# Four steps moved in the engines' orders, and epsilon added from a tile, in a two-layer transformer kernel

## The diff under test

The four lists below are the only places of ORDER that differ; steps that stand elsewhere are unmoved (the rest of the diff there is line breaks). Beside them, eps reads its constant from a tile that VectorE fills at the start, with a tensor_tensor in place of a tensor_scalar.

```diff
 "dve":
-  router:0.0 max:27 router:0.1 max:28 take_turn:21 rec:31
+  router:0.0 max:27 router:0.1 take_turn:21 max:28 rec:31
...
-  router:0.7 hidden:2 hidden:5 take_turn:30 cw_split:0.0 cw_split:0.1 rec:29 cw_split:0.2
+  router:0.7 rec:29 hidden:2 hidden:5 take_turn:30 cw_split:0.0 cw_split:0.1 cw_split:0.2
...
-  weigh:20 weigh:21 weigh:19 hidden:23 add:5 stats:7 eps:7 hidden:22 norm:7
+  weigh:20 weigh:21 weigh:19 add:5 stats:7 eps:7 hidden:23 hidden:22 norm:7
 "pool":
-  scale:22 scale:23 const:3 b_low:2.0 pow:2 scale:20 scale:25 scale:21 scale:24 scale:28
-  scale:31 scale:27 scale:30 scale:26 scale:29 b_low:2.1
+  scale:22 scale:23 const:3 pow:2 scale:20 scale:25 scale:21 scale:24 scale:28
+  scale:31 scale:27 scale:30 scale:26 scale:29 b_low:2.0 b_low:2.1
...
+        eps_tile = sb("eps_tile", [P, TILES])
...
+        eps_known = sem("eps_known")
...
         def _(eng):
             links = [0]
+            eng.memset(eps_tile[:, :], EPS).then_inc(eps_known, 1)
...
             def plus_eps(stage):
                 eng.wait_ge(stats_done, COUNT["stats", stage])
-                eng.tensor_scalar(var[:, stage % 2, :], moments[:, stage % 2, :, 1], EPS, None, ALU.add)\
+                eng.wait_ge(eps_known, 1)
+                eng.tensor_tensor(var[:, stage % 2, :], moments[:, stage % 2, :, 1], eps_tile[:, :], ALU.add)\
                    .then_inc(eps_done, 1)
```

More of the change, by code:

```diff
@@ L45 @@
         turn:1=0 v:6=1 qk:9=6 turn:5=5 qk:8=4 qk:10=0 turn:4=3 turn:7=7 turn:6=2 av:0=1 scores:6=4,7 scores:7=2,3
[L46 to L73, removed]
+        scores:8=5,1 scores:9=7,6 turn:8=3 turn:11=2 qk:12=0 turn:10=3 av:2=4 av:1=6 av:3=7 turn:13=4 turn:9=5 qk:11=2
+        out:0=6 out:3 out:1 turn:12=5 v:5=7 turn:15=3 out:2 turn:14=0 scores:11=4,1 scores:12=5,2 scores:10=0,7 av:5=4
@@ new lines @@
+        av:6=3 av:7=1 av:4=7 turn:18=3 out:5 turn:16=4 turn:17=0 out:6 out:7 turn:19=7 out:4 turn:22=1 qk:15=5 qk:13=2
+        v:7=6 turn:23=7 qk:14=5 v:4=3 x_t:2=1 turn:20=6 scores:15=2,0 scores:13=7,4 scores:14=1,5 turn:21=3 logits:0=0
+        gate_up:1=6 gate_up:2=2 av:9=5 av:11=7 av:10=4 av:8=0 turn:25=1 gate_up:4=3 gate_up:3=5 turn:24=6 gate_up:5=1
+        gate_up:0=7 gate_up:6=0 gate_up:7=4 turn:27=6 turn:30=7 out:10=5 out:8 turn:26=2 turn:28=1 out:11 out:9
+        turn:29=7 turn:31=2 cw_t:0=6 av:12=3 av:15=2 av:13=6 av:14=7 out:12 spread:5=4 spread:3=3 spread:4=1 out:13
@@ new lines @@
+        out:15 out:14 spread:8=0 gate_up:8=6 spread:2=7 spread:6=2 spread:7=3 down:0=1 down:4 down:5 spread:1=4 down:3
+        down:2 down:1 x_t:3=5 down:6 down:7 down:8 gate_up:9=7 logits:1=2 gate_up:11=4 gate_up:10=3 gate_up:14=6
+        gate_up:13=0 gate_up:15=5 x_t:4=1 gate_up:12=2 gate_up:17=7 cw_t:1=3 gate_up:16=4 spread:10=0 qk:17=1
+        spread:11=3 spread:15=5 spread:13=2 qk:16=0 spread:12=6 qk:18=5 v:8=3 scores:17=2,1 scores:16=7,0 scores:18=3,5
+        qk:20=4 spread:17=1 qk:19=6 down:10=0 down:11 spread:16=1 down:15 down:13 spread:14=7 down:17 scores:19=6,4
@@ new lines @@
+        scores:20=2,7 turn:32=1 qk:21=5 down:14 down:9 down:16 down:12 turn:34=3 turn:35=6 turn:33=2 qk:23=1 v:11=0
+        qk:22=4 turn:37=5 x_t:5=7 v:10=6 scores:21=0,3 scores:22=4,2 turn:36=6 v:9=5 qk:25=7 qk:26=3 turn:38=0 qk:24=5
+        v:15=1 turn:39=4 scores:23=0,6 scores:24=5,2 av:17=7 av:18=3 av:16=7 turn:43=4 turn:41=0 qk:27=7 turn:45=3
+        v:12=1 turn:40=0 turn:44=3 scores:26=6,7 scores:25=0,2 scores:27=4,5 av:20=1 av:19=3 turn:42=7 turn:47=6
+        qk:29=1 qk:28=2 turn:46=7 qk:30=0 v:14=6 v:13=5 turn:50=7 av:23=4 av:21=3 av:22=2 scores:28=1,0 scores:29=5,4
@@ new lines @@
+        turn:54=3 turn:51=2 turn:48=6 out:21=7 qk:31=3 out:16 out:19 turn:49=6 turn:55=1 out:23 out:18 out:17 out:22
+        turn:53=4 out:20 turn:52=6 scores:31=3,5 scores:30=2,0 av:25=1 av:26=4 av:24=7 av:27=6 x_t:6=2 turn:57=0
+        turn:59=4 turn:58=3 turn:60=6 logits:2=2 gate_up:19=5 gate_up:23=4 turn:61=0 gate_up:18=2 turn:63=6 turn:62=3
+        turn:56=0 gate_up:20=7 av:30=1 av:29=6 av:31=0 av:28=3 cw_t:2=5 gate_up:21=2 out:24=0 out:30 out:25 out:31
+        out:27 spread:21=1 spread:19=3 spread:20=5 spread:23=6 out:28 out:26 spread:22=7 out:29 gate_up:24=2
@@ new lines @@
+        gate_up:22=5 gate_up:26=1 gate_up:25=3 down:21=4 spread:26=0 x_t:7=5 down:18 spread:25=2 spread:24=6 down:19
+        logits:3=5 gate_up:27=6 gate_up:28=1 gate_up:30=7 down:20 gate_up:29=3 down:24 down:22 gate_up:32=5
+        gate_up:31=2 cw_t:3=0 down:25 gate_up:33=1 down:26 spread:29=6 spread:31=3 down:23 spread:30=7 spread:28=0
+        spread:33=2 down:27=1 gate_up:35=7 down:30 spread:35=0 gate_up:34=4 spread:32=6 spread:34=5 down:31 down:33
+        down:29 down:32 down:28 down:34 down:35""",
@@ L77 @@
         qk_hi:7 take_v:6 qk_hi:8 exp:10 exp:9 heads:0 qk_hi:9 e_hi:1 e_hi:4 qk_hi:10 exp:13 exp:15 exp:14 heads:2
[L78 to L91, removed]
+        exp:12 heads:1 exp:18 heads:3 qk_hi:12 b_hi:2.0 exp:19 exp:17 qk_hi:11 b_hi:1.0 take_v:5 e_hi:2 exp:16 b_hi:1.1
@@ new lines @@
+        e_hi:3 exp:22 heads:6 heads:5 heads:4 exp:23 heads:7 b_hi:0.1 e_hi:0 exp:25 exp:20 qk_hi:15 exp:21 take_v:7
+        qk_hi:13 b_hi:2.1 x_hi:2 qk_hi:14 take_v:4 b_hi:0.0 exp:24 exp:30 exp:31 exp:26 silu:1 exp:28 exp:27 heads:9
+        router_exp:0 exp:29 heads:11 heads:8 heads:10 silu:3 silu:0 silu:2 silu:5 silu:7 silu:4 take_cw:0 heads:12
+        silu:6 heads:13 heads:14 heads:15 silu:8 x_hi:3 silu:9 router_exp:1 silu:10 silu:11 silu:13 silu:12 x_hi:4
+        silu:15 take_cw:1 silu:14 silu:16 qk_hi:17 silu:17 qk_hi:16 qk_hi:18 take_v:8 exp:35 exp:33 qk_hi:20 qk_hi:19
@@ new lines @@
+        exp:32 exp:34 exp:37 exp:36 exp:38 exp:40 exp:39 qk_hi:21 exp:41 qk_hi:23 take_v:11 qk_hi:22 x_hi:5 take_v:10
+        exp:43 exp:42 take_v:9 exp:44 qk_hi:25 qk_hi:24 exp:45 qk_hi:26 heads:17 exp:46 heads:16 heads:18 take_v:15
+        qk_hi:27 exp:47 exp:49 exp:48 take_v:12 exp:53 exp:52 heads:20 exp:51 exp:50 exp:55 qk_hi:29 exp:54 qk_hi:28
+        heads:19 qk_hi:30 gelu:2.1 take_v:13 heads:23 heads:21 heads:22 take_v:14 gelu:2.0 gelu:2.3 gelu:2.2 exp:56
+        qk_hi:31 exp:59 exp:58 exp:57 exp:60 exp:61 heads:26 exp:62 x_hi:6 heads:27 exp:63 router_exp:2 silu:19
@@ L92 @@
+        gelu:3.1 heads:24 heads:25 silu:18 heads:31 gelu:3.0 heads:30 gelu:3.3 heads:28 take_cw:2 silu:21 silu:20
+        heads:29 gelu:3.2 silu:23 silu:22 silu:24 silu:25 x_hi:7 silu:26 silu:27 router_exp:3 silu:28 silu:30 silu:29
+        silu:32 take_cw:3 silu:31 silu:33 silu:35 silu:34""",
     "dve": """
@@ L97 @@
         take_turn:11 rec:14 rec:12 take_turn:9 take_turn:10 take_turn:13 max:17 e_lo:1 rec:19 take_turn:12 rec:18
[L98 to L115, removed]
-        take_turn:48 max:58 take_turn:49 qk_lo:31 rec:59 take_turn:51 take_turn:55 take_turn:53 add:4 take_turn:52
@@ L117 @@
-        rec:58 stats:6 eps:6 max:60 max:61 norm:6 rec:60 rec:57 max:63 max:62 rec:61 x_lo:6 rec:56 rec:62
-        take_turn:59 take_turn:57 router:2.0 router:2.1 rec:63 router:2.2 take_turn:60 take_turn:58 router:2.3
-        take_turn:61 router:2.4 take_turn:63 router:2.5 router:2.6 take_turn:56 router:2.7 take_turn:62 hidden:19
-        cw_split:2.0 hidden:18 cw_split:2.1 cw_split:2.2 hidden:20 hidden:21 weigh:20 weigh:21 weigh:19 hidden:23
-        add:5 stats:7 eps:7 hidden:22 norm:7 hidden:24 weigh:23 x_lo:7 weigh:24 hidden:26 router:3.0 weigh:22
@@ L122 @@
-        hidden:25 router:3.1 weigh:25 weigh:26 router:3.2 router:3.3 router:3.4 hidden:28 hidden:27 router:3.5
-        router:3.6 router:3.7 cw_split:3.1 hidden:29 cw_split:3.0 cw_split:3.2 hidden:30 hidden:31 hidden:33 weigh:30
-        weigh:28 add:6 weigh:29 hidden:32 weigh:33 weigh:31 hidden:35 weigh:35 weigh:32 hidden:34 weigh:34 add:7""",
+        rec:17 take_turn:14 max:22 take_turn:15 e_lo:4 rec:16 max:23 max:21 e_lo:3 rec:22 max:20 b_lo:1.0 e_lo:2 rec:23
+        max:24 max:25 add:0 take_turn:19 stats:2 rec:20 eps:2 take_turn:18 rec:25 take_turn:22 norm:2 take_turn:17
@@ new lines @@
+        take_turn:23 rec:21 take_turn:16 x_lo:2 e_lo:0 max:31 take_turn:20 max:30 max:29 max:26 router:0.0 max:27
+        router:0.1 take_turn:21 max:28 rec:31 rec:24 rec:28 rec:26 b_lo:1.1 hidden:1 router:0.2 take_turn:25 router:0.3
+        router:0.4 router:0.5 router:0.6 rec:30 rec:27 take_turn:24 hidden:0 hidden:3 router:0.7 rec:29 hidden:2
+        hidden:5 take_turn:30 cw_split:0.0 cw_split:0.1 cw_split:0.2 b_lo:0.0 take_turn:26 take_turn:27 hidden:4
+        take_turn:31 take_turn:29 hidden:7 take_turn:28 hidden:6 weigh:3 weigh:4 weigh:5 add:1 stats:3 eps:3 weigh:2
@@ new lines @@
+        weigh:6 weigh:1 norm:3 weigh:7 hidden:8 weigh:8 x_lo:3 add:2 stats:4 router:1.0 router:1.1 hidden:9 eps:4
+        router:1.2 router:1.3 router:1.4 router:1.5 hidden:10 norm:4 hidden:11 router:1.6 router:1.7 cw_split:1.0
+        cw_split:1.1 hidden:13 cw_split:1.2 b_lo:0.1 x_lo:4 hidden:15 hidden:12 weigh:10 hidden:14 weigh:15 weigh:11
```

(21 more changed lines are left out.)

## What the kernel has to compute

```python
x = x + attn_a(layernorm(x), w_q, w_k, w_v, w_o)          # causal, 16 heads of 64
x = x + ffn(layernorm(x), Wr, Wg, Wu, Wd, Sg, Su, Sd)
x = x + attn_b(layernorm(x), Wq, Wk, Wv, Wpost)           # h + P, GELU between, no mask
x = x + ffn(layernorm(x), Wr, Wg, Wu, Wd, Sg, Su, Sd)

def layernorm(x):   # eps = 1e-5, no weights
    return (x - mean(x)) / sqrt(var(x) + eps)
def attn(x):        # per head, s = 256, d = 128
    p = softmax(q @ k.T / 8)
    return concat(p @ v) @ w_o
def ffn(x):         # 16 experts of 64, the best 2 weighted by their softmax, one shared expert of 128
    return sum_e c_e * (silu(x @ Wg_e) * (x @ Wu_e)) @ Wd_e + (silu(x @ Sg) * (x @ Su)) @ Sd
```

## Where the time went without the edit

| | |
|---|---|
| time of three runs | 194.27 us median, 193.84 to 196.77 |
| the profiled execution, slowest core's span | 192.2 us |
| spans of the other cores | 190.8 to 191.8 us |
| busy TensorE matmul, weight load | 186.2 us (97%), 166.2 us (86%) |
| busy VectorE, ScalarE, GpSimd | 151.4 us (79%), 132.3 us (69%), 81.1 us (42%) |
| chain that ended last | TensorE 79%, no visible wait 9%, VectorE 5%, GpSimd 3% |
| granted TensorE clock | 1.000 (0.999 on the slowest core) |

### One profiled run, no edit

How to read it: one execution, slowest core, us unless ns; L and a number is a source line. 1 busy time by engine, 2 the same in 40 slices (tenths; PEclk the granted TensorE clock), 3 DMA queues, 4 the chain that set the end, 5 groups by cost and what they waited for, 6 DMA issues and landing times.

```text
span 192.2 us, 5041 instructions; the slowest of 8 cores (190.8 to 192.2 us)
## 1 busy us (share of the span) xinstructions
PE 186.2 (97%) x1637; PEld 166.2 (86%) x1637; DVE 151.4 (79%) x536; ACT 132.3 (69%) x424; POOL 81.1 (42%) x122
## 2 busy tenths in 40 slices
PE   6999999999999989999999999999999999999994
PEld 6888897897968988999999988788799697999994
DVE  0369878879998795789999898897499889478681
ACT  3289999999987934024799867799986672853320
POOL 5104776688971862110028265737912780010000
PEclk9999999999999999999999999999999999999999
DMA  5903094370000000000000000000000000000010
GB/s 142 209 31 107 18 334 105 131 232 6 0 2 3 0 0 5 0 3 0 0 3 2 5 0 0 3 0 0 3 2 3 2 0 3 0 3 0 2 30 28
DMA packets 2617, 6.82 MB, mean 35 GB/s; under 512 B 416, under 2 KB 928, under 8 KB 2464
## 3 DMA queue, kind: packets, MB, share of 16 engines
q1 hardware_dynamic: 2160, 5.71, 10.2%
q10 hardware_dynamic: 432, 0.79, 1.6%
HBM read 6.23 MB, written 0.26 MB: 34 GB/s over the span
## 4 chain that ended last, share of the span: by engine, by line
PE 79%; issue 9%; DVE 5%; POOL 3%; ACT 1%; POOLq 0%; DVEq 0%
PE bank L682 13%; PE bank L721 12%; PE bank L694 11%; PE bank L708 10%; PE bank L613 9%; PE bank L615 8%; PE bank L614 8%; PE bank L610 4%; POOL probs L483 3%; PE bank L659 2%; PE bank L773 2%; DVE probs_t L888 1%; PE bank L635 1%; DVE xn L845 1%; ACT probs L555 1%
## 5 line engine op out<-in xcount | busy, mean ns | idle before, releaser
L483 POOL TENSOR_TENSOR probs<-probs,rec 128x512 f32<-128x512 f32 x32 | 32.5, 1040 | 31.2 <-DVE rec L881 31.1
L488 POOL TENSOR_TENSOR probs<-probs,rec 128x128 f32<-128x128 f32 x64 | 33.4, 551 | 26.0 <-DVE rec L881 25.9
L888 DVE COPY probs_t<-bank 128x384 f32<-128x384 f32 (+1 forms) x64 | 38.3, 615 | 5.4 <-PE bank L694 5.3
L555 ACT ACTIVATE probs<-bank,negmax 128x256 f32<-128x256 f32 x64 | 29.7, 485 | 5.9 <-DVE negmax L866 5.2
L694 PE MATMUL bank<-ident,probs 128*128 128x128 f32 x224 | 32.2, 276 | 0.5 <-DVE probs_t L888 0.5
L555 ACT ACTIVATE probs<-probs,negmax 128x128 f32<-128x128 f32 x64 | 28.4, 453 | 1.4 <-DVE negmax L874 1.4
L694 PEld LDWEIGHTS bank<-ident,probs 128*128 128x128 f32 x224 | 25.2, 141 | 4.5 <-issue 1.7
L708 PE MATMUL bank<-probs_t,values 128*64 128x256 f32 (+1 forms) x256 | 26.6, 357 | 0.1
L595 ACT ACTIVATE silu_s<-bank 128x256 f32<-128x256 f32 x31 | 11.4, 384 | 20.1 <-DVE raw_e L977 11.3
L708 PEld LDWEIGHTS bank<-probs_t,values 128*64 128x64 f32 x256 | 16.8, 137 | 8.2 <-issue 1.2
L866 DVE TENSOR_REDUCE negmax<-bank 128x2 f32<-128x512 f32 x32 | 20.8, 679 | 2.5 <-PE bank L682 2.5
(11 more groups left out here) (109 smaller groups left out, 446.7 us busy)
## 6 DMA issues: line engine op xcount, KB each, us to landing
raw_w<-in_attn_b SPq DMA_DIRECT2D x3, 512.0 KB, 5.3
raw_e<-in_experts SPq DMA_DIRECT2D x1, 1152.0 KB, 6.3
raw_w<-in_attn_a ACTq DMA_DIRECT2D x3, 256.0 KB, 6.6
raw_w<-in_attn_a SPq DMA_DIRECT2D x3, 256.0 KB, 8.0
raw_e<-in_experts SPq DMA_DIRECT2D x1, 576.0 KB, 5.5
raw_o<-in_attn_a SPq DMA_DIRECT2D x1, 512.0 KB, 4.2
raw_o<-in_attn_b SPq DMA_DIRECT2D x1, 512.0 KB, 6.3
x<-in_x SPq DMA_DIRECT2D x2, 128.0 KB, 6.3
```

What stands on the lines that cost most here:

```text
L483: last = eng.tensor_tensor(probs[:, h % PROBS, :, :], probs[:, h % PROBS, :, :], rec[:, h % PROBS, :].unsqueeze(2).to_broadcast([P, TILES, ...
L488: last = eng.tensor_tensor(part, part, rec[:, h % PROBS, t:t + 1].to_broadcast([P, (t + 1) * P]), ALU.mult)
L555: last = eng.activation(probs[:, h % PROBS, t, 0:keys], scored, ACT.Exp, scale=-1.0 if causal else 1.0, bias=negmax[:, h % PROBS, t:t + 1] ...
L888: eng.tensor_copy(probs_t[:, h % TURNS, 0:cols], bank_of("turn", h)[:, 0:cols]).then_inc(turn_taken, 1)
```

## Measured

The edit cost 0.67% of the run time.

The changed kernel took 196.25 us (median of 22 runs, 194.85 to 214.71) against 194.31 us for the kernel before; the ratio is 1.0067, with a 95% interval of 1.0037 to 1.0097. The profiled execution took 194.85 us, with spans of 191.9 to 193.0 us. So a gain of 0.6% was forecast, and a loss of 0.67% came.

What follows compares the result with a forecast made beforehand. TensorE was taken to bound the kernel, busy for 186.2 of 192.2 us; gains of 0.4, 0.1, 0.5 and 0.25 us sum to 1.25 us, some 0.1 us perhaps returning as waits, giving 193.1 us, between 192.5 and 193.9.

Steps and rivals of the forecast that it cites:

- First gap: TensorE idle 0.47 us at 54.63 us, waiting for the second normalised input; moving a split and a tile operand gain 0.4 us.
- Second gap: TensorE idle 0.14 us at 61.64 us in the chain of waits; a copy before one head's maxima gains 0.1 us.
- Third gap: TensorE idle 0.51 us at 72.00 us; head 29's earlier reciprocals let GpSimd's last scaling end near 70.4, gaining 0.5 us.
- Fourth gap: TensorE idle 0.26 us at 172.90 us; the addition no longer waits behind a product, normalisation 0.5 us earlier, gaining 0.25 us.
- until the second layer: The time the prediction allowed for the split that follows GpSimd's last scaling, in the third gap's step.
- Some 0.1 us may come back as new waits: Allowance set against the summed gains of 1.25 us, for new waits after the four gaps close.
- The strongest way to slower: Maxima and exponentials 0.55 us later hold GpSimd's scalings and the turns; gaps return larger, for 194.9 us.

## Looking back

### Why the prediction was wrong

The main cause of the loss of 0.67%: two weight splits on GpSimd, 2.56 us in all, came to run beside two small subtractions of the router on VectorE. Each of these took 1.15 to 1.18 us in place of 0.19; the copy of a turned head behind them came later, and TensorE, which bounds the kernel, stood for 1.98 us. With the splits started after the subtractions and everything else left as changed, the subtractions took 0.19 us, TensorE stood for at most 0.03 us between 70 and 80 us, and the stretch between TensorE's first and last transposition of a normalised input, the measure that compares cores best, fell from 165.4 to 163.5 us. The kernel before had 165.2 us. The 165.4 us are those of the cores that kept the full clock, so the wait by itself little more than ate up the gains (0.2 us of loss). On the four cores whose clock fell after it the stretch was 167.1 us, 1.9 us more than before, and the slowest core makes the time.

- That TensorE bounds the kernel and that only its gaps count was right.
- First gap, 0.47 us, closed by taking a split away from ahead of the third root: right. TensorE waited for no normalised input any more. The tile of epsilon had no part in it, though: beside a split the addition from a tile took 0.96 us, as long as the one with a constant, and with no split beside it the one with a constant took 0.15 us. Moving the split did it alone.
- Second gap, 0.14 us, closed by copying a turn before a head's maxima: right; TensorE was busy for all of 50 to 65 us on the slowest core.
- Third gap, 0.51 us, closed by the earlier reciprocals of head 29: right for that turn, which waited for nothing. Putting the reciprocals back made the stretch 0.5 us longer than with the splits started later. But in the changed kernel the next turn waited 1.98 us.
- Fourth gap, 0.26 us, closed by the earlier addition: right, the wait for the eighth input is gone.
- The step that failed is that the splits behind the last scaling had "until the second layer". That is their deadline. It leaves out what they hold up where they run. The earlier reciprocals ended the scaling at 68.02 us, and so brought both splits to 67.98 us, onto the subtractions; the kernel before had its second one from 71.82 us, beside copies from PSUM. The kernel before had shown the cost, an addition of 0.96 us (median 0.17) beside a split of 1.28; it was used for the place the split left and not for the place it went to.
- The end of that scaling was also put too late. It was forecast at 70.4 us, when the kernel before had just ended the subtractions (70.42 us); in the changed kernel the splits behind it began 0.24 us before the first of the two. Some 0.5 us of this is the scaling itself. In the kernel before the last two scaling instructions took 1.50 us, beside a weight subtraction of VectorE with two operands in SBUF; in the changed kernel eight in a row, with no such subtraction beside them, took 3.85 us, or 0.96 us for two. That GpSimd was the one held up there is argued from these rows; no run tests it by itself. VectorE in the kernel before, core 7, beside the scaling from 70.36 to 71.86 us:

```profile
70.23 0.19 DVE L963 TENSOR_TENSOR cw_parts<-prob_r,cw_parts 128x32 fp32r<-128x32 f32 x1
70.34 0.68 DVE L811 SCALAR_TENSOR_TENSOR w_lo<-raw_w,w_hi 128x512 fp32r<-128x512 f32 x1
```

- Both moves are needed together. With the reciprocals back, no subtraction was long and the stretch was 164.0 us; with one of the splits back at its old place, one was long, TensorE waited 0.99 us there and 0.5 us in the first gap, and the stretch was 165.2 us. The two moves alone, put on the kernel before, gave both long subtractions again and a wait of 1.73 us.
- "Some 0.1 us may come back as new waits" was mis-sized: 1.98 us of new wait came back, and 1.7 us more on four of the eight cores, where TensorE's clock went from 1.00 to as low as 0.50 after it. They took 4.50 us for 32 matmuls that took 2.82 us at full clock. A fall of the clock was in no step of the prediction.
- Without the overlap the moves are worth 1.7 us by the stretch (165.2 to 163.5), more than the 1.25 us summed. The closed gaps make up 1.38 us of it; the last 0.3 us was not traced.
- The strongest way to slower was put at later maxima and exponentials. They were innocent: with the splits started later, and the maxima in the same places in VectorE's order, TensorE had no such wait.

The Trainium skill, SBUF — State Buffer, section "Who interferes with whom", says that VectorE and GpSimd share a pair of SBUF ports, that a VectorE instruction with two SBUF inputs, or one in a two-port mode, contends with a GpSimd instruction that reads SBUF, and that one of them is then blocked for the whole of the other's instruction. With that rule the traces agree in the main: the held-up operations (variance, both subtractions) read two SBUF tiles, or one against a constant, and ended within about 0.1 us after the split they met; the reciprocal (one input, 0.17 us) and the operations with an operand in PSUM kept their lengths. One case stands apart: a third subtraction of two SBUF tiles started 0.03 us after the recorded start of a split and kept its 0.18 us, while the same one, started 0.29 us after a split with the two moves alone on the kernel before, took 1.02 us.

### What to carry to other kernels

Before work is moved on GpSimd, list what VectorE does at the new time. Here operations of 0.19 us with two SBUF operands took 1.15 to 1.19 us beside a GpSimd split of 1.28 us, while copies from PSUM kept their lengths, so such a split is better placed beside work that reads PSUM. Moving one thing earlier moves what is queued behind it as well, and a step with slack in its own deadline can still delay others. Where the order leaves it to chance, a wait on a step of the other engine fixes it: here one line took away the whole loss.

### What the runs showed of the hardware that was not expected

After a single idle time of 1.98 us of TensorE its granted clock fell to 0.50 of full on four cores of eight in one execution, and after one of 1.73 us on four of eight in another; the profiled executions with waits of 0.99 and 0.74 us there kept 1.00 in the means of nearly all cores (0.998 the least). 0.50 is the lower of its two levels, 1.2 against 2.4 GHz. The runs without a trace say the same in numbers. Such a fall leaves a mean clock of about 0.99. Among all cores of all runs whose mean clock was above 0.9, these had it, by the wait at that turn in the profiled execution at full clock:

| wait at that turn | cores with a mean clock of 0.983 to 0.991 |
|---|---|
| 1.98 us (the changed kernel) | 63 of 166; 21 of 22 runs had at least one |
| 1.73 us (the two moves alone on the kernel before) | 19 of 54 |
| 0.99 us (one split put back) | 4 of 64 |
| 0.74 us (reciprocals put back) | 1 of 70 |
| 0.5 us (the kernel before, on the chips of the experiments) | 7 of 174 |
| none (the splits started later) | 1 of 72 |

So the fall is not tied to this wait alone, but the long one made it common. Which cores fell went neither by die nor by core number, and what decides it was not found. The Trainium skill, TensorE: Matmul & The Clock Gate, section "What's actually happening", gives 1.2 and 2.4 GHz as the two states of the clock gate; by that, the 0.67 that core 4 shows from 75 to 77 us is a mixture of the two. The trace agrees, with 0.50 in the stretch before and 1.00 in the one after.
